# First groups of an AdaLN block: modulation rows spread by TensorE, x loaded first, filter poles summed two steps later

**Profiler page.** How to read it: one execution, slowest core, us unless ns; L and a number is a source line. 1 busy time by engine, 2 the same in 40 slices (tenths; PEclk the granted TensorE clock), 3 DMA queues, 4 the chain that set the end, 5 groups by cost and what they waited for, 6 DMA issues and landing times.

```text
span 650.0 us, 11171 instructions
## 1 busy us (share of the span) xinstructions
PE 591.7 (91%) x3062; PEld 423.7 (65%) x3062; DVE 507.9 (78%) x1079; ACT 396.5 (61%) x913; POOL 231.7 (36%) x249
## 2 busy tenths in 40 slices
PE   1499999989255999999999999999999999999997
PEld 0244454447144777777877778777777877778775
DVE  4888888621325898988889898898988889898884
ACT  5378778751231675756656665575756657665565
POOL 1445545410220434414245241434414245241430
PEclk9999999999657999999999999999999999999999
DMA  7866777629612012031110202112031111202001
GB/s 182 251 197 224 233 222 218 231 70 304 227 46 74 0 42 66 24 89 48 41 58 30 67 30 80 48 40 65 24 89 48 41 55 34 67 29 82 16 0 32
DMA packets 57184, 60.54 MB, mean 93 GB/s; under 512 B 2560, under 2 KB 48464, under 8 KB 57040
## 3 DMA queue, kind: packets, MB, share of 16 engines
q1 hardware_dynamic: 52784, 54.05, 27.5%
q10 hardware_dynamic: 4384, 6.29, 2.8%
HBM read 47.47 MB, written 12.86 MB: 93 GB/s over the span
## 4 chain that ended last, share of the span: by engine, by line
PE 81%; DMA 6%; DVE 5%; ACT 3%; issue 3%; POOL 1%; SPq 0%; ACTq 0%; DVEq 0%; POOLq 0%
PE bank L993 32%; PE bank L1011 20%; PE bank L924 11%; PE bank L1063 6%; PE bank L914 6%; DMA convolved<-stage 3%; PE bank L1028 2%; PE bank L947 2%; DVE hid_lo L346 1%; PE bank L971 1%; DMA modulation<-xv 1%; DMA mod<-modulation 1%; DVE hid L732 1%; DMA toep_front<-wmod 1%; DVE res L670 0%
## 5 line engine op out<-in xcount | busy, mean ns | idle before, releaser
L346 DVE TENSOR_TENSOR hid_lo<-hid,hid_hi 128x512 fp32r<-128x512 f32 x176 | 150.3, 861 | 26.0 <-ACT hid_hi L527 23.8
L526 ACT ACTIVATE hid<-bank,w_sb 128x512 f32<-128x512 f32 x112 | 76.9, 686 | 77.4 <-PE bank L993 71.5
L924 PE MATMUL bank<-hT,win_taps 128*128 128x512 f32 (+2 forms) x192 | 88.5, 597 | 0.0
L993 PE MATMUL bank<-h2T_hi,w_hi 128*128 128x512 f32 x208 | 86.1, 414 | 1.6 <-DVE h2T_lo L735 1.5
L993 PE MATMUL bank<-h2T_lo,w_hi 128*128 128x512 f32 x208 | 82.6, 397 | 0.0
L993 PE MATMUL bank<-h2T_hi,w_lo 128*128 128x512 f32 x208 | 82.6, 397 | 0.0
L1011 PE MATMUL bank<-hid_hi,w_down_hi 128*128 128x512 f32 x192 | 80.3, 418 | 0.9 <-DVE hid_lo L346 0.3
L828 POOL TENSOR_SCALAR rstd<-mv 128x4 f32<-128x4 f32 x32 | 7.2, 225 | 202.4 <-DVE mv L684 202.4
L527 ACT ACTIVATE hid_hi<-bank,w_sb 128x512 fp32r<-128x512 f32 x112 | 76.4, 682 | 0.0
L1011 PE MATMUL bank<-hid_lo,w_down_hi 128*128 128x512 f32 x192 | 75.4, 393 | 0.0
L1011 PE MATMUL bank<-hid_hi,w_down_lo 128*128 128x512 f32 x192 | 75.0, 391 | 0.0
(11 more groups left out here) (117 smaller groups left out, 1176.5 us busy)
## 6 DMA issues: line engine op xcount, KB each, us to landing
toep_middle<-filter SPq DMA_DIRECT2D x8, 1024.0 KB, 6.7
toep_front<-filter SPq DMA_DIRECT2D x6, 1024.0 KB, 6.9
mod<-modulation SPq DMA_DIRECT2D x16, 384.0 KB, 3.5
mod<-modulation SPq DMA_DIRECT2D x16, 256.0 KB, 4.2
gate_rows<-stage ACTq DMA_DIRECT2D x16, 256.0 KB, 4.0
convolved<-stage SPq DMA_DIRECT2D x16, 256.0 KB, 5.4
xin<-x SPq DMA_DIRECT2D x16, 256.0 KB, 2.8
x_now<-gate_rows SPq DMA_DIRECT2D x16, 256.0 KB, 3.3
```

Of the source, the lines that this page charges most:

```text
L346: engine.tensor_tensor(ring(hid_lo, k), ring(hid, k), ring(hid_hi, k).bitcast(F32), ALU.subtract).then_inc(S["lo_pool" if k in LO_POOL els ...
L526: act.activation(ring(hid, k), UB[q % 4][:, :], ACT.Relu, bias=bias)
L924: i = pe.matmul(by_sequence(dst[:, :])[:, :, lag:], win_taps[:, at:at + P], by_sequence(h[:, :])[:, :, 0:length - lag], start=lag == 0, st ...
L993: i = pe.matmul(dst, w[:, column:column + width], x[:, :], start=first, stop=last)
```

**Old kernel.**

| what | value |
|---|---|
| time, median of 3 runs | 652.96 us |
| the profiled execution, own time | 651.84 us |
| its span | 650.0 us |
| TensorE busy, whole span | 591.7 us (91%) |
| TensorE busy from 0 to 38.3 us | 16.68 us |
| TensorE busy from 38.3 to 74 us | 34.61 of 35.7 us |
| VectorE busy from 0 to 38.3 us | 26.81 us |
| ScalarE busy from 0 to 38.3 us | 19.01 us |

**Computes.**

```python
mod = (silu(c) @ wmod).reshape(32, 6, 1, 128)
sa, ca, ga, sb, cb, gb = (mod[:, i] for i in range(6))
h = layernorm(x) * (1 + ca) + sa                 # per sequence
z = rmsnorm(h, pre_norm_w) @ in_proj_w.T         # 384 wide
z = causal_conv3(z, short_w) + short_b           # depthwise, 3 taps
x2, x1, v = split(z, 3)
filt = sum(residues * exp(log_poles * t), over 16 poles)   # 128 x 256
xv = x1 * v
y = (causal_conv(xv, filt) + xv * D_skip) * x2   # by Toeplitz matmuls
x = x + ga * rest_of_the_mixer(y, h)             # then the feed-forward block
```

**Change tried.** The modulation rows of groups 0 and 1 are written by four matmuls into two PSUM banks, the stationary operand being one column of the identity repeated 128 times, and VectorE reads them there; the DMA of modulation rows begins with group 2. x of group 0 is loaded by itself, second on SyncE's queue; wmod and time are issued by ScalarE. The sums over the poles move from steps 0 and 1 to steps 2 and 3.

```diff
+        FIRST_MOD = (bank[2], bank[3])
@@ block.sync
             sp.dma_start(cst[:, :], setup[:, 0:setup_w - length]).then_inc(S["setup_in"], 16)
-            sp.dma_start(wmod_sb, wmod).then_inc(S["wmod_in"], 16)
-            sp.dma_start(time, setup[:, setup_w - length:]).then_inc(S["time_in"], 16)
+            sp.dma_start(res3[:, 0:TILES, :], x_tok[:, 0:TILES, :]).then_inc(S["x_first"], 16)
+            sp.dma_start(win_sb, win).then_inc(S["win_in"], 16)
             row_copies(bias2, 0, 3, batch)
             row_copies(taps_row, 3, 6, P)
-            sp.dma_start(win_sb, win).then_inc(S["win_in"], 16)
-            sp.dma_start(res3[:, 0:P1_LAG * TILES, :], x_tok[:, 0:P1_LAG * TILES, :]).then_inc(S["x_in0"], 16)
+            sp.dma_start(res3[:, TILES:P1_LAG * TILES, :], x_tok[:, TILES:P1_LAG * TILES, :]).then_inc(S["x_in0"], 16)
...
             for s in range(2):
-                sp.dma_start(mod1[s][:, :], mod_rows(0, 2, s)).then_inc(mod1_in[s], 16)
+                sp.dma_start(mod1[s][:, :], mod_rows(0, 2, s + 2)).then_inc(mod1_in[s], 16)
...
             load_x(P1_LAG, 2 * P1_LAG, "x_in1")
-            load_mod1(2)
             load_x(2 * P1_LAG, NG, "x_in2")
-            load_mod1(3)
@@ block.scalar
+            act.dma_start(wmod_sb, wmod).then_inc(S["wmod_in"], 16)
+            act.dma_start(time, setup[:, setup_w - length:]).then_inc(S["time_in"], 16)
             act.wait_ge(S["setup_in"], 16)
@@ block.vector, step
                 if has(s, 0, loop):
-                    dve.wait_ge(mod1_in[odd], s * 8 + (8 if odd else 16))
-                    normalise(s, lambda j: tok(s, j), lambda j: tok(s, j), mod1[odd], (0, 2), (1, 2), "cent_s", "rstd1_s").then_inc(S["h_s"], 1)
+                    if isinstance(s, int) and s < 2:
+                        dve.wait_ge(S["mod_bcast"], 1)
+                        rows_now = FIRST_MOD[s]
+                    else:
+                        dve.wait_ge(mod1_in[odd], s * 8 - (8 if odd else 0))
+                        rows_now = mod1[odd]
+                    normalise(s, lambda j: tok(s, j), lambda j: tok(s, j), rows_now, (0, 2), (1, 2), "cent_s", "rstd1_s").then_inc(S["h_s"], 1)
 
             def setup_part(s):
-                if s == 0:
+                if s == 2:
                     sum_poles(0, EARLY_POLES)
-                elif s == 1:
+                elif s == 3:
                     sum_poles(EARLY_POLES, poles)
 
-            dve.wait_ge(S["x_in0"], 16)
+            dve.wait_ge(S["x_first"], 16)
             statistics(0, "bn1", "mvar1")
@@ block.tensor, after the two matmuls with wmod
+            pe.wait_ge(S["mod01_ready"], 1)
+            for b in range(2 * SEQ):
+                only_b = ident[0:batch, b:b + 1].to_broadcast([batch, P])
+                i = pe.matmul(FIRST_MOD[b // SEQ][:, b % SEQ * 2 * P:(b % SEQ + 1) * 2 * P], only_b, mod_sb[:, 0:2 * P], start=True, stop=True)
+            i.then_inc(S["mod_bcast"], 1)
             pe.wait_ge(S["mod_ready"], 1)
```

More of the change, by code:

```diff
@@ L181, in adaln_block @@
         wmod_sb = toep_front[:, wmod_at:]
-        names = """down_in setup_in time_in wmod_in win_in raw_in w_in x_in0 x_in1 x_in2 rows_in mod_out filt_out silu mod_mm mod01_ready mod01_out mod_a mod_b mod_c mod_ready
+        names = """down_in setup_in time_in wmod_in win_in raw_in w_in x_first x_in0 x_in1 x_in2 rows_in mod_out filt_out silu mod_mm mod01_ready mod01_out mod_bcast mod_a mod_b mod_c mod_ready
         half_set decay_done filt_acc filt_zero filt_sum filt_d win_scaled w_hi_s w_lo_s w_lo_pool gate_set
```

**Estimate beforehand.** TensorE, gapless from 39.39 us, bounds the first phase by when it can start. 652.96 + 3.5 (ScalarE's later loop) + 2.0 (TensorE's slow first stretch) = 658.5 us, range 654.8 to 660.6 us; slower 0.85.

**Outcome.** The edit cost 0.88% of the run time.

The kernel with the change takes 657.91 us (median of 6 runs, 656.93 to 659.65) against 652.78 us for the kernel before in the same comparison (6 runs, 650.54 to 653.53). The ratio is 1.0088, with a 95% interval of 1.0066 to 1.0110: slower by 0.9%.

The account below looks back on a forecast made before the run.

Parts of the forecast that it names:

- the start of the loop sets the end: First phase: TensorE runs without a gap from 39.39 us, so what counts is when it can start there.
- ScalarE's wait for the filter makes the loss: Ahead of ScalarE's loop: idle from near 34.5 us until the filter is ready at 40.9 us; 3.5 us lost.
- The other side: Poles finish before ScalarE gets to its wait; its loop starts near 35.2 us, 2.8 sooner, time 650.2 us; faster given 0.08.
- group 0 starts about 1.0 us sooner: VectorE's start: with x early and modulation rows spread by TensorE, it goes straight on, about 1.0 us before 15.52 us.
- group 3's normalisation ends near 36.2 us: Ahead of the loop: ten poles, 4.7 us, leave its path; end expected about 36.2 us instead of 40.18, 34.5 at best.
- the term of 3.5 us: ScalarE's first hnorm of the loop begins near 41.5 us instead of 37.97 us, 3.5 us lost and not made up.
- TensorE's first stretch after some 7 us of idle time runs slowly, for about 2 us: TensorE's loop start: after idling some 7 us, half rate would cost about 2 us more, counted as likely.

**Why the kernel became slower, and what the prediction had right.**

The main cause is where the poles, the 16 terms of the filter, are summed: put last before the loop (steps 4 to 15 of phase 1), they make the finished filter the last thing for which the loop waits. With the sums put back into steps 0 and 1, and all else as changed, the ratio to the kernel before is 0.9989 (0.9973 to 1.0004) instead of 1.0088; with only the sums moved it is 1.0130.

- That the start of the loop sets the end: held. ScalarE's first hnorm of the loop (the scaled group that TensorE takes in) begins at 42.84 us instead of 37.97, 4.87 us later, the first step takes 1.46 us more, and the convolution starts 6.32 us later.
- That ScalarE's wait for the filter makes the loss: it is the hold in the changed kernel, 9.79 us of idle time ended by the filter's last operation. The other side, that the poles finish before ScalarE gets to its wait, did not come: ScalarE was there at 33.4 us, the filter at 42.18 us. But this wait is only the first of three. With the filter's terms in a tile of their own and without that wait, only 2.34 of the 6.32 us at the convolution's start came back (ratio 1.0069, an interval that overlaps that of the whole change), because VectorE was still busy with poles until 42.3 us and group 4 came late. With ten poles left out as well, the time was that of the kernel before (ratio 0.9999), and then the modulation rows of group 4, loaded behind the filter's store, were what VectorE waited for, until 45.59 us. The prediction saw the first hold only.
- That group 0 starts about 1.0 us sooner: this step failed. It started at 15.43 us against 15.52, 0.1 us. VectorE's waits ahead of group 0, 0.62 us for x and 0.40 us for the modulation rows, are gone as forecast. But VectorE waits for two copies together ahead of its further modulation rows, the bias rows (48 KB) and the tap rows (384 KB), both now issued behind x and the input weights; the tap rows, issued second at 2.65 us, landed last, 6.22 us later. VectorE, which had gone on at 7.80 us before, went on at 8.89 us, and those 1.1 us took up what had been saved. It uses the tap rows only from 13.66 us on, so this wait came with the shared semaphore and not with the data; parting the two was not tried. The start moves between executions: in the five kernels profiled with the new front end group 0 starts between 14.97 and 16.30 us, in step with the end of this wait (VectorE goes on between 8.44 and 9.72 us), and in the two with the old one at 15.52 and 16.04 us.
- That group 3's normalisation ends near 36.2 us: it ended at 37.57 us (36.43 + 1.14), 0.9 us of the 1.4 us being the gain at the start that did not come, if it passes on whole; where the rest went is not shown. So the filter was ready at 42.18 us, not 40.9, and the term of 3.5 us measured 4.87.
- That TensorE's first stretch after some 7 us of idle time runs slowly, for about 2 us: it did, after 8.83 us, for 1.46 us. With nine matmuls whose results nobody reads put into the idle time, the granted clock of the first step was 1.00 instead of 0.82 and the step took 7.08 us instead of 8.53. The two levels are 1.2 and 2.4 GHz. The Trainium skill's page "TensorE: Matmul & The Clock Gate", section "What's actually happening", says that TensorE's clock is gated to half by default and that activity releases it; the trace agrees, with the same pair of 512-column matmuls (line 958 of the changed kernel) at 2.08 us early on, at 23.89 us, and at 1.02 us after further work, at 31.84 us.

The predicted 658.5 us and the measured 657.91 us lie close together in part by luck. The wait was 1.4 us longer than forecast (4.87 against 3.5) and the slow first step 0.5 us cheaper (1.46 against 2.0), so that the trace shows 6.3 us of loss where 5.5 were forecast, while the medians differ by 5.1 us. The ratio's interval, 4.3 to 7.2 us (0.0066 and 0.0110 of 652.78), holds both. The profiled spans even differ by 7.7 us: early in phase 3, behind the convolution, two more pieces of TensorE's work ran at a lower granted clock than in the kernel before, 18 matmuls at 0.58 instead of 0.68 (7.24 against 6.26 us) and eight at 0.51 instead of 0.78 (1.71 against 1.22 us). As the profiled execution of the changed kernel is 1.6 us above its median and that of the kernel before 0.9 us below, these 1.4 us need not belong to the change.

**What to carry to other kernels.**

Before work is moved off one path, list every engine and queue that waits for its result, and when each would reach that wait: here a sum moved out of the way of two groups became the last thing ahead of a loop, on ScalarE because the filter's terms lay in a tile that the loop writes, on VectorE by program order and on SyncE by the order of its queue. Taking one of such holds away shows the next, so only undoing the move tells its price. Idle time of the engine that bounds the loop costs more than its length, as its first work afterwards can run slowly: here 1.46 us on top of 8.83.

**What the runs showed of the hardware.**

- After a gap of only 2.40 us TensorE's first step of the loop took 8.63 us at a granted clock of 0.82 (the changed kernel with the pole sums put back into steps 0 and 1), while after 1.41 us it took 7.07 us at 1.00 (the kernel before). So in that execution a loop start that was 1.0 us earlier gave nothing: the slower step cost 1.56 us.
- The price of a slow step behind a gap varied from 1.46 to 2.62 us against the 7.07 us of the kernel before: 8.53 us after a gap of 8.8 us (the changed kernel), 8.63 after 2.4 (pole sums put back), 8.99 after 5.0 (the filter's terms in a tile of their own) and 9.69 after 8.0 (the pole sums moved alone). It does not follow the length of the gap. Nor does the fall of the clock follow it alone: ahead of the convolution TensorE had the same two gaps, 1.44 and 0.78 us, in the kernel before and in the changed one, and its first piece ran at a granted clock of 1.00 in one and of 0.71 in the other. What sets it stays open.
- Over the early pair of 512-column matmuls that took 2.08 us instead of 1.02 in the changed kernel, the profile's granted clock reads 1.00 (23.89 to 25.97 us). There the duration tells of the slow clock and the column does not.
- VectorE's pass over group 0 with the modulation rows read from PSUM took 1.11 us for four tiles, from SBUF 1.14 us: reading them in PSUM cost nothing here.
